# Cross-attention in a two-layer decoder: another order of the q and k columns, V and the output projection by halves, three bulk loads on ACT's queue

**Profile.** The page is one execution under the profiler, slowest core; times in us unless marked ns, Lnnn a source line. Parts: engine busy times, 40 slices in busy tenths (PEclk is TensorE's granted clock), DMA queues, the critical chain, the costliest instruction groups (busy, mean ns, idle before and its releaser), DMA issues. The chain is left out here.

```text
span 1996.3 us, 41195 instructions
## 1 busy us (share of the span) xinstructions
PE 1440.7 (72%) x15112; PEld 986.1 (49%) x15285; DVE 1278.7 (64%) x3068; ACT 810.5 (41%) x1170; POOL 723.3 (36%) x635
## 2 busy tenths in 40 slices
PE   3998368776738454688889889888447667753997
PEld 2666134444427343466666556565324444432665
DVE  5887246656647532678778778787426566663775
ACT  1332235544411111455555556555226445531331
POOL 4678202222424110234454444544400233223565
PEclk9999679888975556899999999999868778775998
DMA  1222464665425304213123033030055755542231
GB/s 42 59 79 64 89 93 105 117 114 118 100 83 163 95 6 87 38 38 44 33 55 44 27 51 54 12 44 12 28 95 105 108 137 117 92 84 77 85 89 59
DMA packets 204946, 146.70 MB, mean 73 GB/s; under 512 B 18724, under 2 KB 177667, under 8 KB 204772
## 3 DMA queue, kind: packets, MB, share of 16 engines
q1 hardware_dynamic: 204260, 143.43, 34.1%
q0 software_dynamic: 512, 0.85, 0.2%
HBM read 70.51 MB, written 26.74 MB: 49 GB/s over the span
## 5 line engine op out<-in xcount | busy, mean ns | idle before, releaser
L1922 POOL TENSOR_TENSOR l_attn_p_lo<-l_attn_prob,l_attn_p_hi 64x1024 f16<-64x1024 f32 x64 | 184.6, 2884 | 384.3 <-ACT l_attn_p_hi L2020 384.3
L535 DVE TRANSPOSE_TENSOR_REDUCE l_xattn_mt<-l_xattn_score 128x32 f32<-128x1024 f32 x128 | 159.2, 1244 | 168.2 <-PE l_xattn_score L683 166.7
L491 ACT ACTIVATE l_xattn_prob<-l_xattn_score 128x1024 f32<-128x1024 f32 x128 | 130.9, 1023 | 250.8 <-PE l_xattn_score L698 250.8
L427 POOL TENSOR_SCALAR l_xattn_var_eps<-l_xattn_mv 128x8 f32<-128x8 f32 x16 | 8.3, 520 | 415.7 <-DVE l_xattn_mv L581 415.7
L2011 ACT ACTIVATE l_attn_prob<-l_attn_score 128x1024 f32<-128x1024 f32 x64 | 65.5, 1023 | 169.2 <-PE l_attn_score L2238 169.2
L2205 PE MATMUL l_attn_bank<-l_attn_wv,l_attn_xT 128*128 128x512 f32 x256 | 132.1, 598 | 1.7 <-issue 1.2
L2254 PE MATMUL l_attn_score<-l_attn_v_hi,l_attn_p_hi 128*128 128x65 f16 x896 | 90.2, 196 | 58.2 <-issue 47.3
L2276 PE MATMUL l_attn_extra<-l_attn_wo,l_attn_oT 128*128 128x128 f32 x1024 | 129.4, 279 | 3.3 <-ACT l_attn_oT L2001 2.5
L2020 ACT ACTIVATE l_attn_p_hi<-l_attn_score 64x1024 f16<-64x1024 f32 x128 | 130.3, 1018 | 1.6
L2276 PEld LDWEIGHTS l_attn_extra<-l_attn_wo,l_attn_oT 128*128 128x128 f32 x1024 | 120.4, 192 | 19.1 <-issue 15.7
L683 PE MATMUL l_xattn_score<-q_st,k_st 128*64 128x256 f16 x1024 | 97.0, 321 | 45.1 <-DMA k_st<-l_xattn_k_lo 29.1
(11 more groups left out here) (354 smaller groups left out, 3841.8 us busy)
## 6 DMA issues: line engine op xcount, KB each, us to landing
l_xattn_x<-after_l_attn SPq DMA_DIRECT2D x16, 512.0 KB
l_xattn_c<-in_ctx_dram SPq DMA_DIRECT2D x16, 512.0 KB, 12.0
q_st<-l_xattn_q_hi SPq DMA_DIRECT2D x128, 64.0 KB
k_st<-l_xattn_k_hi SPq DMA_DIRECT2D x32, 256.0 KB, 7.6
l_xattn_x_res<-after_l_attn SPq DMA_DIRECT2D x16, 512.0 KB, 4.0
l_xattn_num<-l_xattn_av SPq DMA_DIRECT2D x32, 256.0 KB, 3.3
l_xattn_rec<-l_xattn_recs SPq DMA_DIRECT2D x64, 128.0 KB
after_l_xattn<-l_xattn_y SPq DMA_DIRECT2D x16, 512.0 KB, 8.2
```

The costliest lines, as they stand in the source:

```text
L491: nc.scalar.activation(prob[:, t2, :], score[t2][:, :, :].rearrange("p a c -> p (a c)"), ACT.Exp)\
L535: nc.vector.tensor_reduce(mt[:, :], score[t2][:, :, :].rearrange("p a (c q) -> p (a c) q", q=32), AX.X, ALU.max, apply_transpose=True).the ...
L1922: nc.gpsimd.tensor_tensor(p_lo[64:128, t2, :, 1, :], prob[64:128, t2, :, :], p_hi[64:128, t2, :, 1, :], ALU.subtract).then_inc(p_lo1_ok, 1)
```

**Old kernel.**

| what | value |
|---|---|
| time, median of 3 runs | 2010.17 us (2002.83 to 2025.02) |
| the profiled execution's own time | 1998.02 us |
| its span in the profile | 1996.3 us |
| mean granted TensorE clock | 0.853 of full speed |
| PE matmul busy | 1440.7 us (72%) |
| PE weight load busy | 986.1 us (49%) |
| DVE (VectorE) busy | 1278.7 us (64%) |
| ACT (ScalarE) busy | 810.5 us (41%) |
| POOL (GpSimd) busy | 723.3 us (36%) |
| ACT waiting for L698 before the exp of L491 | 250.8 us |
| DVE waiting for L683 before the maxima of L535 | 166.7 us |

**Task.**

```python
qh = (q @ Wq + bq).reshape(B, Tq, H, HD)
kh = (k @ Wk + bk).reshape(B, Tk, H, HD)
vh = (v @ Wv + bv).reshape(B, Tk, H, HD)
logits = jnp.einsum('bqhd,bkhd->bhqk', qh, kh) * scale
...
attn = jax.nn.softmax(logits, axis=-1)
out = jnp.einsum('bhqk,bkhd->bqhd', attn, vh).reshape(B, Tq, D)
return out @ Wo + bo
...
x = _layernorm(x + _L0_xattn_ref(x, ctx_1024, ctx_1024, ...), axis=-1)
```

**Patch.** The columns of q and k are put in another order, so that each of the 12 q placements reads and writes every fourth partition, where it took a block of neighbouring ones; this is also done in latent attention. In cross-attention alone, V's projection and its copies run one half in each of two slots; the output projection runs one half in slot 6 and one in slot 7; the residual's second half and the statistics move to slot 0 of the next group; and the loads of x, context and residual are issued by ScalarE.

```diff
+Q_FROM, Q_ORDER = "k (f h d) -> k d f h", "k (d f h) -> k d f h"
+K_FROM, K_ORDER = "k (f h d) -> k d h f", "k (d h f) -> k d h f"
...
-                        r = 32 * part + 8 * h4
-                        sp.dma_start(q_st[r:r + 8, u, :, h4, :], src[32 * h4:32 * h4 + 32, :])\
-                          .then_inc(q_placed[u], DMA)
+                        own = slice(32 * part + h4, 32 * part + 32, 4)
+                        sp.dma_start(q_st[own, u, :, h4, :], src[h4:P:4, :]).then_inc(q_placed[u], DMA)
...
             def group(i, u):
                 n = 2 * i + u
-                if not (isinstance(n, int) and n >= GROUPS - 2):
-                    sp.wait_ge(cT_ps, 2 * n + 2)
-                    sp.sem_inc(passed, 1)
-                    load(n + 2, u)
                 if positive(n):
-                    load_residual(n - 1)
                     place_o(n - 1, *prev_group(i, u))
...
+            def load_residual(n):
+                if positive(n):
+                    act.wait_ge(res_done, 2 * n)
+                    act.sem_inc(passed, 1)
+                act.dma_start(x_res[:, :, :], tiles_of(x_in, n)).then_inc(res_loaded, DMA)
...
-                    if X_T < r <= V + 1 and not is_last(n):
+                    if X_T < r <= V and not is_last(n):
                         for h in range(2):
                             evacuate(n + 1, ni, nu, r - 1, h)
...
                     exp(t, r % 2)
+                    if r == 0 and not (isinstance(n, int) and n >= GROUPS - 2):
+                        act.wait_ge(cT_ps, 2 * n + 2)
+                        act.sem_inc(passed, 1)
+                        load(nc.scalar, n + 2, u)
+                    if r == 2 and positive(n):
+                        load_residual(n - 1)
+                    if r in (V + 1, V + 2) and not is_last(n):
+                        evacuate(n + 1, ni, nu, V, r - V - 1)
...
+                    if r == 0 and positive(n - 1):
+                        residual(n - 2, 1)
                     if not (is_last(n) and r == T - 1):
                         row_max(t + 1, (r + 1) % 2)
+                    if r == 0 and positive(n - 1):
+                        for h in range(2):
+                            half_stats(n - 2, h)
+                        moments(n - 2)
...
                         elif r == OUT + 1:
-                            for h in range(2):
-                                residual(n - 1, h)
-                            for h in range(2):
-                                half_stats(n - 1, h)
-                            moments(n - 1)
+                            residual(n - 1, 0)
...
-                    for h in range(2):
-                        if r <= V and not is_last(n):
-                            prepare(n + 1, ni, nu, r, h)
-                        if r == OUT and positive(n):
-                            project_o(n - 1, h, after_v=not is_last(n))
+                    if r <= V + 1 and not is_last(n):
+                        for h in range(2) if r < V else (r - V,):
+                            prepare(n + 1, ni, nu, min(r, V), h)
+                    if r >= OUT and positive(n):
+                        project_o(n - 1, r - OUT, after_v=not is_last(n))
```

More of the change, by code:

```diff
@@ L258, in cross_attention, with load @@
         PARTS = ((q_hi, q_lo, q_hi), (k_hi, k_hi, k_lo))
-        def load(n, u):
-            nc.sync.dma_start(x_sb[:, u, :, :], tiles_of(x_in, n)).then_inc(x_loaded[u], DMA)
-            nc.sync.dma_start(c_sb[:, u, :, :], tiles_of(ctx_in, n)).then_inc(c_loaded[u], DMA)
+        def load(queue, n, u):
+            queue.dma_start(x_sb[:, u, :, :], tiles_of(x_in, n)).then_inc(x_loaded[u], DMA)
+            queue.dma_start(c_sb[:, u, :, :], tiles_of(ctx_in, n)).then_inc(c_loaded[u], DMA)
         with nc.Block() as block:
@@ L276, in _ @@
                 for u in range(2):
-                    load(u, u)
+                    load(nc.sync, u, u)
                 sp.wait_ge(w_loaded, 12 * DMA)
@@ L290, in _ @@
                 scale = float(HD) ** -0.5
[L291 to L298, removed]
+                nc.vector.tensor_scalar(wq_p[:, :].rearrange(Q_ORDER, h=4, f=4),
+                                        wq[:, :].rearrange(Q_FROM, h=4, f=4), scale, None, ALU.mult).then_inc(w_ready, 1)
+                nc.vector.tensor_copy(wk_p[:, :].rearrange(K_ORDER, h=4, f=4),
+                                      wk[:, :].rearrange(K_FROM, h=4, f=4)).then_inc(w_ready, 1)
+                for n, f, order, source in ((0, scale, Q_ORDER, Q_FROM), (1, 1.0, K_ORDER, K_FROM)):
+                    nc.vector.tensor_scalar(rows_p[0:1, n, :].rearrange(order, h=4, f=4),
+                                            rows[0:1, n, :].rearrange(source, h=4, f=4), f, None, ALU.mult)\
                       .then_inc(w_ready, 1)
@@ L377, in spread_recs @@
                       .then_inc(recs_in, DMA)
-            def load_residual(n):
-                if positive(n):
-                    sp.wait_ge(res_done, 2 * n)
-                sp.sem_inc(passed, 1)
-                sp.dma_start(x_res[:, :, :], tiles_of(x_in, n)).then_inc(res_loaded, DMA)
             def store(n):
@@ L408, in _ @@
             run_groups(sp, group)
-            load_residual(GROUPS - 1)
             place_o(GROUPS - 1, GROUPS // 2 - 1, 1)
@@ L450, in _ @@
             deviations(GROUPS - 1)
-        X_T, Q, C_T, K, V, NONE, OUT = range(T - 1)
+        X_T, Q, C_T, K, V, _, OUT = range(T - 1)
         @block.scalar
@@ L520, in _ @@
             copy_av(TILES - 1, T - 1, GROUPS // 2 - 1, 1)
+            load_residual(GROUPS - 1)
         @block.vector
@@ L610, in _ @@
             run_groups(dve, group)
+            residual(GROUPS - 2, 1)
+            for h in range(2):
+                half_stats(GROUPS - 2, h)
+            moments(GROUPS - 2)
             reciprocals(GROUPS - 1, GROUPS // 2 - 1, 1)
@@ L1809, in _ @@
                     nc.vector.memset(neg_half[:, :], -0.5).then_inc(cleared, 1)
-                    perm = "k (f h d) -> k h d f"
                     dve.wait_ge(w_loaded, 10 * DMA)
                     scale = float(LATENT) ** -0.5
[L1813 to L1816, removed]
+                    nc.vector.tensor_scalar(wq_p[:, :].rearrange(Q_ORDER, h=4, f=4),
+                                            wq[:, :].rearrange(Q_FROM, h=4, f=4), scale, None, ALU.mult).then_inc(b_ready, 1)
+                    nc.vector.tensor_scalar(rows_p[0:1, 0, :].rearrange(Q_ORDER, h=4, f=4),
+                                            rows[0:1, 0, :].rearrange(Q_FROM, h=4, f=4), scale, None, ALU.mult)\
                       .then_inc(b_ready, 1)
@@ L1830, in _ @@
                     dve.wait_ge(w_cols, 2)
[L1831 to L1834, removed]
+                    nc.vector.tensor_copy(wk_p[:, :].rearrange(K_ORDER, h=4, f=4),
+                                          score[0][:, 0, 0:P].rearrange(K_FROM, h=4, f=4)).then_inc(b_ready, 1)
+                    nc.vector.tensor_copy(rows_p[0:1, 1, :].rearrange(K_ORDER, h=4, f=4),
+                                          score[0][0:1, 1, 0:P].rearrange(K_FROM, h=4, f=4)).then_inc(b_ready, 1)
                     nc.vector.tensor_copy(bo_all[:, :], score[1][:, 0, 0:P]).then_inc(b_ready, 1)
@@ L1879, in place @@
                         for part, src in enumerate(PARTS[0]):
-                            r = 32 * part + 8 * h4
-                            sp.dma_start(q_st[r:r + 8, u, :, h4, :], src[32 * h4:32 * h4 + 32, :]).then_inc(placed[u], DMA)
+                            own = slice(32 * part + h4, 32 * part + 32, 4)
+                            sp.dma_start(q_st[own, u, :, h4, :], src[h4:P:4, :]).then_inc(placed[u], DMA)
             def load_residual(n, i, u):
```

**Effect.** Change in run time: -5.0%.

The kernel after took 1914.35 us (median of 4 runs, 1903.1 to 1921.81) beside 2013.45 us for the kernel before (median of 4 runs, 2002.83 to 2025.02). The ratio is 0.9502, with a 95% interval of 0.9425 to 0.9579: about 100 us less, more than twice what was forecast. The profiled execution's own time was 1919.62 us. Ratios are taken over fast runs alone, and a gain in us is worked out from the ratio, so it can differ by a few us from the difference of the two medians beside it.

The account below looks back on a forecast made before the run. No engine was taken as full in cross-attention: a tile's ring of scores, maxima, exp and values sets the pace, plus bubbles per group. Saving 3.5 us in some 12 groups takes 42 us off 2010, giving 1968 us (1928 to 2010).

Parts of the forecast that it names:

- the 42 us of the forecast: Cross-attention: 3.5 us saved a group, in full in some 12 of 16 groups, off 2010 us.
- the one that gave the order of the columns nothing: The q and k placements: new column order leaves count and size of transfers as they are, so no gain.
- The estimate for the halves: Cross-attention slots: V's copies in two pieces gain 1.5 us a group, halved projection and later statistics about 1 us.
- The estimate for the queue: Group start: SyncE reaches q and k placements earlier, 2 us of wait gone; issuing loads costs ACT 1 us.
- The feared block: Context's load holds ACT's queue about 6 us in 12 groups: 72 us, ending near 2040 us; slower by over 1%: 0.13.
- the sum: Cross-attention, per group: 1.5 + 1 + 2 - 1 = 3.5 us.

**Why the prediction was wrong.**

The direction held and the size did not: 1968 us was forecast, with a range of 1928 to 2010 us, and 1914.35 us was measured. That the direction held owes much to luck: 30 of the 42 us of the forecast stood for a part that measured nothing alone, and the largest part of the gain came from one that was priced at nothing.

The main cause of the measured outcome is the new order of the q and k columns. With that order alone the kernel took 1935.33 us beside 2008.55 us (ratio 0.9641), and with everything but that order 1967.61 us (ratio 0.9822). Within it the written end counts: with only the writes of the q placements spread to every fourth partition the kernel took 1942.56 us beside 2002.29 us, and with only the reads spread 2013.0 us. The way to the time is the start of a group. Twelve q placements go through SyncE's queue ahead of the three DMAs of the k placement, and the scores wait for the last of these. When the placements wrote 8 neighbouring partitions, that last DMA landed 11.6 us (median) after its issue, and DVE waited 166.7 us for the scores over both cross-attentions; with the new order alone it landed after 6.8 us and DVE waited 99.8 us, 67 us less in a profiled span that is 62 us shorter. A group of eight tiles took 35.5 us where it had taken 39.5 us.

The step that failed is the one that gave the order of the columns nothing, because the count and size of the transfers stay as they are. Count and size did stay, 204260 packets and 143.43 MB, but with the order alone their packets took 29.7% of the DMA engines' time in a span of 1934.6 us, where they had taken 34.1% of 1996.3 us. A transfer's time is not given by its packets and bytes; which partitions it writes counts too.

The Trainium skill bears on it in "SBUF — State Buffer", section "Door 1: The DMA port swizzle": bits 2 to 4 and bit 6 of the partition number choose one of 16 ports, and DMA bandwidth goes by the number of ports reached. By that rule 8 neighbouring partitions reach 2 ports and every fourth of 32 reaches 8. The written end agrees in direction: with it alone the queue's share of the DMA engines' time over the latent attention, where the same placements are made, is 14.7% instead of 19.9%. The read end, 8 ports and then 16 by the same rule, shows no gain (20.5%). No run here shows the ports themselves, so that they are the reason is inferred.

The estimate for the halves, 1.5 us for V's copies and 1 us for the output projection and statistics in each group, fell when they stand alone: 2003.3 us beside 2008.55 us, ratio 0.9995 (0.9954 to 1.0036). The reading of the slots was right, since the two exps around V's copies moved from 5.95 us to 3.45 us apart in that kernel. What failed here is the step from a shorter slot to a shorter group. The group ends in the wait for k, and k's time goes by another way: from the group's first scores through the residual, its load, the division's moves and the q placements in SyncE's queue, its last DMA went out 30.1 us after them in one group before and 29.1 us with the halves alone. So PE's wait for k rose from 65.4 to 99.1 us, and a group took 39.8 us where it had taken 39.5. Work that was taken out of a slot ahead of this wait made the wait longer and the kernel no faster. What the halves are worth beside the new order, where that wait is nearly gone, was not measured by itself; in the kernel after, PE waits 46.9 us for k again, where it was 23.4 us with the order alone.

The estimate for the queue, 2 us a group less 1 us for ACT, was too small. With the loads on ACT alone the kernel took 1975.89 us beside 2008.55 us (ratio 0.9851, 0.9774 to 0.9927), which is 30 us, where 1 us net in 12 groups is 12 us. Its reason failed too: SyncE was to reach the q and k placements sooner, because the context's load no longer held it for up to 10.77 us. But that load's issue was done at 1600.58 us, and SyncE's next issue waited for the residual until 1604.01 in any case. With the loads on ACT the q placements began no sooner after a group's first scores (19.4 us for 19.5 us in the groups compared); k's last DMA landed after 8.6 us instead of 11.6. Why it landed sooner stays open; likely it is that the load no longer runs beside it. The feared block did not come: the context's load took at most 0.84 us to issue on ACT in that kernel, and 1.45 us in the kernel after. "DMA: Bandwidth & Descriptors" of the Trainium skill, section "Queues, rings and completion order", says that each DMA engine consumes its descriptors in ring order, and that SyncE and ScalarE own a row of rings each. The trace is in line with the ring order: k, issued behind the q placements on the same queue, landed sooner when they became cheaper, 6.8 us instead of 11.6 with the new order alone.

So the sum had the parts in the wrong proportion. Forecast were 30 us for the halves, 12 us for the queue and 0 for the order; measured alone were 1, 30 and 72 us, together 103 us, against 100 us for the change as a whole, with some 15 us of uncertainty on each of the two larger parts.

**What to carry to other kernels.**

Cost a small on-chip DMA by the partitions that it writes as well as by its bytes: where a transfer of this kind (64 KB into 8 partitions) can write partitions that are spread and not a block of neighbours, choose the order of the operand's columns so that this comes out, and measure it. When a stage's groups wait for a DMA at their start, follow the way to that DMA back through the queue that issues it, since slots made shorter ahead of that wait only lengthen it. A long issue in a queue costs time only if the queue is not going to wait behind it anyway. Where a wait ends on the last of several DMAs in one queue, cheaper DMAs ahead of it bring it in.

**What the runs showed of the hardware that was not expected.**

- Twelve placements of 64 KB, writing 8 partitions each, took 4.1 us more packet time on all 16 DMA engines when the 8 were neighbours than when they were every fourth of 32. Spreading the 32 partitions that they read gained nothing (20.5% against 19.9% of the DMA engines' time over the latent attention).
- Cheaper DMAs need not show in the time. In latent attention the placements fell from 19.9% to 15.1%, yet its exps spanned 1412.9 - 811.4 = 601.5 us before and 1374.9 - 772.6 = 602.3 us after, as these rows of the kernel before and of the kernel after show (first and last start of the exps). What did shorten there is PE's wait for k ahead of the first of them, from 18.2 us before to 12.9 us after.

```profile
L2011 ACT ACTIVATE l_attn_prob<-l_attn_score x64: 1023/1023/1030, 811.4 to 1412.9; 128x1024 f32<-128x1024 f32 x64
```

```profile
L2019 ACT ACTIVATE l_attn_prob<-l_attn_score x64: 1023/1023/1030, 772.6 to 1374.9; 128x1024 f32<-128x1024 f32 x64
```

- Behind a wait TensorE can be slow for some microseconds. In the kernel before, PE idled 4.92 us ahead of the scores at 1600.23; the granted clock was 0.50 of full speed (1.2 GHz) in 1600 to 1606 us and 1.00 (2.4 GHz) in 1612 to 1630 us, and eight score matmuls took 1.06 us in the first stretch and 0.63 us in the second. The mean granted clock over the second cross-attention was 0.79 before (1480 to 1800 us) and 0.86 with the order alone (1443 to 1735 us). How much of the gain came by the clock was not measured.
